# Queries and keys of an f32 attention in two groups of 32 rows, one for each of the two score matmuls

### What is the reference?

```python
q = (x @ Wq.T + bq).reshape(B, M, H, dqk)      # M = 196, H = 8, dqk = 4
k = (x @ Wk.T + bk).reshape(B, M, H, dqk)
v = (x @ Wv.T + bv).reshape(B, M, H, dv)
scores = jnp.einsum('bmhd,bnhd->bhmn', q, k) / math.sqrt(dqk)
scores = jnp.where(scores >= 0, scores, 0.2 * scores)
beta = jax.nn.softmax(scores, axis=-1)
out = jnp.einsum('bhmn,bnhd->bmhd', beta, v).reshape(B, M, C)
return gamma * out + x
```

### What was edited?

The weights and biases of queries and keys are laid out as a copy on rows 0 to 31, zeros on rows 32 to 63 and a copy on rows 64 to 95. The projection becomes two products of 96 columns each, queries and keys side by side in the same bank, instead of one of 64 columns. km has two masked copies on 96 rows in place of four on 32: on rows 0 to 31 heads 0 and 1 of the unit, on rows 64 to 95 heads 2 and 3. So ScalarE writes qm twice and km twice (before, km four times), on 96 partitions. Score matmul j reads rows 64j to 64j + 31 of qm and km. Shapes, number and targets (bank j of SB) of the score matmuls stay.

```diff
--- before.py
+++ after.py
@@ -39,6 +39,7 @@
 HALF = 2
 HEADS = 8
 QK = D // HEADS
+QKP = 3 * QK
 DV = D // HEADS
 HU = 4
 UNITS = BLK * (HEADS // HU)
@@ -215,11 +216,11 @@
         muk = sb("muk", [P, DC])
         omr = sb("omr", [P, DC])
         omk = sb("omk", [P, DC])
-        wqk = sb("wqk", [P, DC, 2 * QK])
-        bq = sb("bq", [QK, 1])
-        bk = sb("bk", [QK, 1])
-        bqm = sb("bqm", [QK, 2])
-        bkm = sb("bkm", [QK, HU])
+        wqk = sb("wqk", [P, DC, 2 * QKP])
+        bq = sb("bq", [QKP, 1])
+        bk = sb("bk", [QKP, 1])
+        bqm = sb("bqm", [QKP, 2])
+        bkm = sb("bkm", [QKP, HU // 2])
         wvv = sb("wvv", [P, DC, D])
         bv = sb("bv", [TB, D])
         gam = sb("gam", [P, 1])
@@ -228,8 +229,8 @@
         we = sb("we", [P, DC, EXPERTS * D])
         be = sb("be", [EXPERTS, D])
         idn = sb("idn", [P, P])
-        qmask = sb("qmask", [QK, 2])
-        kmask = sb("kmask", [QK, HU])
+        qmask = sb("qmask", [QKP, 2])
+        kmask = sb("kmask", [QKP, HU // 2])
         rk = sb("rk", [TB, BLK, EXPERTS])
         epsc = sb("epsc", [TB, BLK])
         mhalf = sb("mhalf", [TB, BLK])
@@ -263,8 +264,8 @@
         h2 = [sb(f"h2{i}", [TB, BLK, D]) for i in range(2)]
         h2T = sb("h2T", [P, DC, T])
 
-        qm = sb("qm", [QK, 2, T])
-        km = sb("km", [QK, HU, T])
+        qm = sb("qm", [QKP, 2, T])
+        km = sb("km", [QKP, HU // 2, T])
         vs = [sb(f"vs{i}", [TB, BLK, HEADS, DV + 1]) for i in range(2)]
         pr = [sb(f"pr{i}", [TB, HU, T]) for i in range(PRING)]
         pT = sb("pT", [TB, 2, 2 * T])
@@ -630,9 +631,10 @@
             def queries_keys(s):
                 pe.wait_ge(where["h2T"].drained, where["h2T"].count("h2T", s))
                 o = free("qk", s)
-                for k in range(DC):
-                    last = mm(o[0:2 * QK, 0:T], lhsT=wqk[:, k, :], rhs=h2T[:, k, :], start=(k == 0),
-                              stop=(k == DC - 1))
+                for i in range(2):
+                    for k in range(DC):
+                        last = mm(o[0:QKP, i * T:(i + 1) * T], lhsT=wqk[:, k, i * QKP:(i + 1) * QKP], rhs=h2T[:, k, :],
+                                  start=(k == 0), stop=(k == DC - 1))
                 last.then_inc(where["qk"].filled, 1)
 
             def scores(s, n):
@@ -642,8 +644,9 @@
                     pe.wait_ge(where["qk"].drained, where["qk"].count("qk", s))
                 o = free(f"S{n}", s)
                 for j in range(HU // 2):
-                    last = mm(o[0:TB, j, :], lhsT=qm[:, n % 2, k * TB:(k + 1) * TB],
-                              rhs=km[:, 2 * j:2 * j + 2, :].rearrange("p h t -> p (h t)"), start=True, stop=True)
+                    mine = slice(2 * QK * j, 2 * QK * j + QK)
+                    last = mm(o[0:TB, j, :], lhsT=qm[mine, n % 2, k * TB:(k + 1) * TB],
+                              rhs=km[mine, :, :].rearrange("p h t -> p (h t)"), start=True, stop=True)
                 last.then_inc(S.filled, 1)
 
             def turn_probs(s, n):
@@ -915,10 +918,9 @@
                 if s > 0:
                     filled(f"S{UNITS - 1}", s - 1)
                 for i in range(2):
-                    go(qm[:, i, :], o[0:QK, 0:T], ACT.Identity, scale=qmask[:, i:i + 1], bias=bqm[:, i:i + 1])
-                for j in range(HU):
-                    last = go(km[:, j, :], o[QK:2 * QK, 0:T], ACT.Identity, scale=kmask[:, j:j + 1],
-                              bias=bkm[:, j:j + 1])
+                    go(qm[:, i, :], o[0:QKP, 0:T], ACT.Identity, scale=qmask[:, i:i + 1], bias=bqm[:, i:i + 1])
+                for j in range(HU // 2):
+                    last = go(km[:, j, :], o[0:QKP, T:2 * T], ACT.Identity, scale=kmask[:, j:j + 1], bias=bkm[:, j:j + 1])
                 last.then_inc(where["qk"].drained, 1)
 
             def drain_scores(s, n):
@@ -1281,6 +1283,9 @@
     def cols(w):
         return w.reshape(w.shape[0] // P, P, *w.shape[1:]).swapaxes(0, 1)
 
+    def twice(w):
+        return np.concatenate([w, np.zeros_like(w), w])
+
     f = np.float32
     head = np.arange(QK) // (QK // HEADS)
     laid = {
@@ -1303,9 +1308,9 @@
         "w_v": cols(a["L0_ffn_W_v"].T),
         "mu_r": cols(a["L0_ffn_mu_r"]),
         "mu_k": cols(a["L0_ffn_mu_k"]),
-        "w_qk": cols(np.concatenate([a["L1_attn_Wq"], a["L1_attn_Wk"]]).T),
-        "b_q": a["L1_attn_bq"].reshape(QK, 1),
-        "b_k": a["L1_attn_bk"].reshape(QK, 1),
+        "w_qk": cols(np.concatenate([twice(a["L1_attn_Wq"]), twice(a["L1_attn_Wk"])]).T),
+        "b_q": twice(a["L1_attn_bq"].reshape(QK, 1)),
+        "b_k": twice(a["L1_attn_bk"].reshape(QK, 1)),
         "w_vv": cols(a["L1_attn_Wv"].T),
         "b_v": np.tile(a["L1_attn_bv"], (TB, 1)),
         "gamma": np.tile(a["L1_attn_gamma"], (P, 1)),
@@ -1316,8 +1321,8 @@
 
 
         "ident": np.eye(P, dtype=f),
-        "q_mask": (head[:, None] // HU == np.arange(2)[None, :]).astype(f) * f((QK // HEADS) ** -0.5),
-        "k_mask": (head[:, None] % HU == np.arange(HU)[None, :]).astype(f),
+        "q_mask": twice((head[:, None] // HU == np.arange(2)[None, :]).astype(f) * f((QK // HEADS) ** -0.5)),
+        "k_mask": np.concatenate([(head[:, None] % HU == j + np.arange(2)[None, :]).astype(f) for j in (0, HU, HU // 2)]),
         "rank": np.tile(np.arange(EXPERTS, 0, -1, dtype=f), (TB, BLK, 1)),
     }
     nc = _bacc.Bacc("TRN2", target_bir_lowering=False, num_devices=1)
```

### What did one profiled run look like?

How to read it: one execution, slowest core, us unless ns; L and a number is a source line. 1 busy time by engine, 2 the same in 40 slices (tenths; PEclk the granted TensorE clock), 3 DMA queues, 4 the chain that set the end, 5 groups by cost and what they waited for, 6 DMA issues and landing times.

```text
span 5641.9 us, 91616 instructions
## 1 busy us (share of the span) xinstructions
PE 4906.7 (87%) x31232; PEld 4210.1 (75%) x31232; DVE 3743.1 (66%) x7504; ACT 3992.4 (71%) x9410; POOL 4457.2 (79%) x3336
## 2 busy tenths in 40 slices
PE   4789889889889888888889889898898898898897
PEld 4677777777777777777777777777777777777776
DVE  3666666667667667667667666666666666676753
ACT  4777777777777777777776776777776777777752
POOL 5988888888788788788788788788787888887850
PEclk7889989999999999999989999999999999999987
DMA  4222222222222222222222222222222222222100
GB/s 107 57 46 59 67 53 57 67 52 58 69 48 60 65 54 60 59 60 60 55 64 60 53 64 61 53 58 67 53 59 66 54 56 69 49 60 70 45 33 23
DMA packets 730352, 328.61 MB, mean 58 GB/s; under 512 B 631286, under 2 KB 655136, under 8 KB 729632
## 3 DMA queue, kind: packets, MB, share of 16 engines
q1 hardware_dynamic: 729888, 322.76, 23.3%
HBM read 307.75 MB, written 14.90 MB: 57 GB/s over the span
## 4 chain that ended last, share of the span: by engine, by line
PE 42%; DVE 25%; ACT 21%; issue 8%; POOL 3%; SPq 1%; DVEq 0%; DMA 0%; ACTq 0%; POOLq 0%
DVE X L1061 10%; PE G L696 10%; PE YB L578 6%; PE SB L555 6%; PE G L618 4%; ACT dA L864 4%; DVE xbs L1038 2%; PE SB L655 2%; PE SB L645 2%; PE G L599 2%; ACT dt L848 2%; ACT soft L848 2%; PE G L668 2%; ACT y L879 2%; DVE hg L1177 2%
## 5 line engine op out<-in xcount | busy, mean ns | idle before, releaser
L1061 DVE TENSOR_TENSOR_SCAN X<-dA,X 128x392 f32<-128x392 f32 x2048 | 1875.5, 957 | 1198.4 <-ACT dA L864 1168.7
L473 POOL TENSOR_TENSOR X<-X,Cb 128x784 f32<-128x784 f32 x1024 | 1894.9, 1851 | 5.4 <-DVE X L1061 5.4
L463 POOL TENSOR_TENSOR X<-u,Bb 128x784 f32<-128x784 f32 x1024 | 1894.7, 1850 | 2.3 <-DMA Bb<-proj_rows 2.3
L864 ACT ACTIVATE dA<-dt,negA 128x195 f32<-128x195 f32 x4096 | 1521.1, 417 | 279.5 <-DVE X L1061 242.5
L578 PE MATMUL YB<-idn,X 128*98 128x128 f32 x8192 | 1138.8, 287 | 28.4 <-POOL X L473 28.4
L578 PEld LDWEIGHTS YB<-idn,X 128*98 128x98 f32 x8192 | 964.3, 135 | 126.3 <-issue 74.9
L696 PE MATMUL G<-hg,we 128*128 128x196 f32 x4096 | 758.0, 343 | 32.8 <-DVE hg L1177 32.7
L696 PEld LDWEIGHTS G<-hg,we 128*128 128x128 f32 x4096 | 715.6, 200 | 45.5 <-issue 43.9
L555 PE MATMUL SB<-hT,win 128*128 128x196 f32 x2048 | 528.3, 430 | 183.8 <-ACT pT L944 165.1
L555 PEld LDWEIGHTS SB<-hT,win 128*128 128x128 f32 x2048 | 483.1, 257 | 213.7 <-ACT hT L805 191.5
L645 PE MATMUL SB<-km,qm 32*98 32x392 f32 x1024 | 403.5, 514 | 151.1 <-DVE xbs L1046 142.5
(11 more groups left out here) (147 smaller groups left out, 7396.5 us busy)
## 6 DMA issues: line engine op xcount, KB each, us to landing
Bb<-proj_rows SPq DMA_DIRECT2D x256, 392.0 KB, 4.4
Cb<-proj_rows SPq DMA_DIRECT2D x256, 392.0 KB, 3.8
Gb<-gate_rows SPq DMA_DIRECT2D x64, 784.0 KB, 4.7
px<-in_x SPq DMA_DIRECT2D x1024, 36.8 KB
out<-ob SPq DMA_DIRECT2D x64, 196.0 KB
dtin<-proj_rows SPq DMA_DIRECT2D x64, 98.0 KB, 2.8
we<-in_w_e SPq DMA_DIRECT2D x1, 2048.0 KB
proj_rows<-pj SPq DMA_DIRECT2D x64, 25.3 KB
```

What stands on the lines that cost most here:

```text
L463: tt(X[(GROUPS * s + g) % RING][:], u[q % 2][:, c:c + 1, :].broadcast_to([P, NG, T]), Bb[:, NG * ng:NG * (ng + 1), :], ALU.mult).then_inc( ...
L473: tt(t[:], t[:], Cb[:, n0:n0 + NG, :], ALU.mult).then_inc(prod_ready, 1)
L864: last = go(dA[i % DRING][:, j, 1:T], dt_[q % 2][:, c, 1:T], ACT.Exp, scale=negA[:, c, n:n + 1])
L1061: v.tensor_tensor_scan(t, dA[i % DRING].rearrange("p n t -> p (n t)"), t, 0.0, ALU.mult, ALU.add).then_inc(scan_done, 1)
```

### How fast was the old version?

| | before |
|---|---|
| time, median of three | 5640.89 us |
| profiled execution: time, span | 5643.64 us, 5641.9 us |
| TensorE (PE) busy | 4906.7 us, 87% |
| GpSimd (POOL) busy | 4457.2 us, 79% |
| ScalarE (ACT) busy | 3992.4 us, 71% |
| VectorE (DVE) busy | 3743.1 us, 66% |
| score matmuls, L645 | 403.5 us, 1024 records |
| granted TensorE clock, mean | 0.907 of full speed |

### Did it help?

About level: a run takes 0.24% less time than it did.

With the change the kernel takes 5628.2 us (median of 11 runs, 5625.65 to 5632.28) against 5641.04 us (11 runs): a ratio of 0.9976, 95% interval 0.9968 to 0.9984, 12.8 us less.

The account below looks back on a forecast made before the run. TensorE was taken to set most of the time, with 42% of the chain that ended last. 5640.9 - 27 (scores) + 19 (projection), rounded for a small ScalarE gain, gave 5630 us, range 5595 to 5664.

Parts of the forecast that it names:

- the score matmuls to be on the path: Score matmuls: 84 us less busy time over 256 units, about 27 us of it on the path by L645's 2% of the chain.
- one of four records of a unit to vanish: Score unit: last record of the first matmul runs beside the first of the second, saving 0.33 us a unit.
- 19 us for the doubled projection: Projection: four records become eight, 0.8 us more an image, about half a microsecond hidden, 0.3 us not, 19 us in all.
- ScalarE's two dropped key writes: ScalarE's km writes: two of four dropped save up to 1 us, met by starting 0.8 us later; nothing booked.
- the steady stage alone: Whole run: effects counted per unit or image, 27 us saved and 19 us added, without separate terms for filling or emptying.

### Why the prediction came close, and which of its steps failed

The prediction was 5630 us, 10.9 us less, with 5595 to 5664 us as the range; measured were 5628.2 us. Direction and size came out, but by luck: the terms of the sum were wrong and met near the right number.

- It took the score matmuls to be on the path that sets the pace, because their line held 2% of the chain that ended last, and booked 27 us for them. This step failed. With the unit (two score matmuls) cut from 1.48 to 0.84 us, 53 images in the middle of the run still took 4522.2 us against 4521.9 us. The time went into waits behind the units, which VectorE ends (waits for hg from 32.7 to 78.8 us, and one for VectorE's queue from 19.3 to 58.4 us); behind one unit 0.64 us saved stands beside 0.65 us of longer waiting. With the overlap taken out and all else kept, the kernel ran in 0.9972 of the time before, as fast as with it (0.9976).
- It expected one of four records of a unit to vanish under the overlap. That was mis-sized: in three units of four two vanished, some 0.64 us instead of 0.33 us, as the two matmuls start 7 ns apart and not end to start; in the fourth it was one, 0.33 us, as predicted. It changed nothing in the whole, as the term did not count.
- It booked 19 us for the doubled projection. That failed too: with one projection instead of two and the rest of the change kept, the kernel took 5625.98 us (0.9975 of the time before, against 0.9976), no difference that can be measured. The projections did grow, by 40 us of busy time over the run, but did not lengthen the whole. Without the overlap and in the layout of 64 columns it is another matter: there, with two key writes, the doubled projection took the ratio from 0.9995 to 1.0016, some 12 us.
- It booked next to nothing for ScalarE's two dropped key writes, because what they save was to meet the later start. This is the step that hid the cause. With the two writes put back and all else of the change kept, the kernel took 5641.11 us, 0.9998 of the time before: the whole gain was gone.
- It argued by the steady stage alone. In the profiled executions the gain lies outside: 4.6 us before the fourth image's projection and 10.1 us after the 57th, against nothing in between.

The main cause of the measured 12.8 us is therefore that ScalarE drains queries and keys with four instructions instead of six: with the two put back, 0.9998 instead of 0.9976. At the third image, while the pipeline fills, this keeps the drain off the path behind the lengthened projection. It is a joint effect, and not the drain's alone: the two writes dropped in the kernel before gave 0.9995 (0.9985 to 1.0005), the overlap with one projection and four writes, in the new layout, gave 0.9990, and the doubled projection with neither gave 1.0026. From that 1.0026 the overlap leads to 0.9998 and the shorter drain to 0.9972, and both together to 0.9976, so the overlap has nothing left to give once the drain is short. Where in the run the time is saved differs: with the overlap taken out and the short drain kept, half of the gain lay in the middle (85.19 us an image), where the kernel after has none of its own.

How 0.2 us became more is to be seen at the third image. With the writes put back, the expert matmuls begin 10.82 us after the projection instead of 10.64 us, and then their 32 records take 8.12 us instead of 5.54 us: the first 5.25 us of them were granted 0.50 of full speed, the lower level, 1.2 GHz, where with the shorter drain all of them had 2.4 GHz. Both kernels have TensorE waiting for VectorE ahead of these matmuls, 2.16 and 1.98 us before the first score unit and 1.07 and 1.26 us before the experts. One such slow group here and one in the emptying (7.79 against 5.55 us) make most of the 3.4 and 2.7 us that the two traces differ by at the ends. That the slower drain brought the fall of the clock about is argued from this coincidence; no run changed the clock alone, and the profiled execution with the writes put back shows 7.3 us of the 13 us by which the medians differ.

What stays open: with the same instructions but the projection on 64 instead of 96 columns and the drain on 32 instead of 96 partitions, and no overlap, the time was 1.0016 instead of 0.9972. Neither of the two theories that were tested had foreseen this. In the traces the pair parts at the second image: the third image's projection follows the second's after 81.2 us in the slower kernel and after 78.7 us in the faster. The granted clock falls in other places in the two, but it does not sort them: from 402.9 to 423.0 us, around the third image's expert matmuls, the slower one has 1.00 and the faster 0.92. So the 0.44% has no shown cause, and differences of a quarter per cent between such variants cannot be added up as if each part had its price.

Nor was it settled what closes the loop that sets 85.3 us an image. VectorE's row maximum belongs to it: cut by 1.64 us an image it brought 1.66 us an image and the whole to 0.9798. Cut by 0.4 us an image, it brought 0.25 us an image and 0.9947. But with either cut the images no longer came evenly (mostly 82.6 and 84.6 us in turns, and 83.4 and 87.2 us), and with the larger the granted clock rose from 0.92 to 0.93 in the steady stage, so the clock can have a part. Changes of TensorE's scores and projection and of ScalarE's key writes moved the pace little, to 85.19 to 85.41 us; even that is 6.9 us less or 4.7 us more over 53 images, no small thing beside 12.8 us.

### What carries over to other kernels?

A share of the chain that ended last says that the work was on one path, not that the end moves when it is cut: look for the wait that the next instruction takes up as soon as its engine is early, and here that was VectorE's, behind the units. In a software pipeline compare the pace in the middle and the two ends by themselves, before a small total is explained by a per-image saving, and remember that one profiled execution is one sample. And when a change has companions (here a doubled projection and two writes fewer), take each away in turn, and in pairs: the part the change is named for may give nothing once a companion is there.

### What did the runs show that was not expected?

- Two f32 matmuls of 32 rows and 392 columns, on rows 0 to 31 and 64 to 95 and into different banks, ran side by side in both their passes in three units of four: 0.84 us from the unit's start to the next matmul, against 1.48 us on the same rows with the same two banks. Directly behind the matmuls of L705, which use eight rows, they started 0.33 us apart, and the unit took 1.07 us against 1.41 us.
- A delay of 0.2 us ahead of the expert matmuls went with a fall of the granted clock over the 20 us around them from 1.00 to 0.83 and with 2.6 us more for 32 matmul records (8.12 against 5.54 us). The Trainium skill, "TensorE: Matmul & The Clock Gate", section "HAM oscillation — how this bites in real kernels", tells of a kernel whose TensorE waits between groups of matmuls, there for a DMA, and starts the next group at the lower clock. This case's trace agrees in part: the slow group stands behind waits of 2.16 and 1.07 us for VectorE, but behind waits of 1.98 and 1.26 us in the faster kernel the same group ran at 2.4 GHz.
- Taking a net 116 us of busy time off the engine with the largest share of the chain left the steady pace at 85.32 us an image, to within 0.01 us.
